# The loads of the spectral phase, moved from two issuing queues to one

## The diff under test

Every load of the forward tables, of the filter's spectrum and of the inverse tables is issued from the gpsimd queue. Before, the odd tables (forward and inverse) and all of the filter's spectrum were issued from the sync queue. The waits, buffers and sizes stay; what stays on the sync queue in this phase is the transposing loads of `kv` and the stores of the weight jobs.

```diff
-    gTF = [bld.dsem(f"p3gTF{i}", ("gpsimd", "sync")[i % 2]) for i in range(TFD)]
-    gKH = [bld.dsem(f"p3gKH{i}", "sync") for i in range(2)]
+    gTF = [bld.dsem(f"p3gTF{i}", "gpsimd") for i in range(TFD)]
+    gKH = [bld.dsem(f"p3gKH{i}", "gpsimd") for i in range(2)]
     TID = 4
-    gTI = [bld.dsem(f"p3gTI{i}", ("gpsimd", "sync")[i % 2]) for i in range(TID)]
+    gTI = [bld.dsem(f"p3gTI{i}", "gpsimd") for i in range(TID)]
...
                     par = gjob % TFD
-                    eng = ("gpsimd", "sync")[par % 2]
+                    eng = "gpsimd"
                     if gjob - TFD >= 0:
                         bld.wait(rec, eng, "T", ld_tok[gjob - TFD])
...
                 if kc >= 2:
-                    bld.wait(rec, "sync", "V", pw_done[kc - 2])
+                    bld.wait(rec, "gpsimd", "V", pw_done[kc - 2])
                 elif gg >= 1:
                     last_same = KC - 1 - ((KC - 1 - kc) % 2)
-                    bld.wait(rec, "sync", "V", pw_prev[last_same])
+                    bld.wait(rec, "gpsimd", "V", pw_prev[last_same])
                 for ri in range(2):
-                    bld.dma(rec, "sync", gKH[kp],
+                    bld.dma(rec, "gpsimd", gKH[kp],
                             Kh[kp][ri][:, :], env["khat_sp"][ri, kc, gg])
...
                     par = gidx % TID
-                    eng = ("gpsimd", "sync")[par % 2]
+                    eng = "gpsimd"
                     if gidx - TID >= 0:
                         bld.wait(rec, eng, "T", inv_mm[gidx - TID])
```

## The program it belongs to

```python
q = einsum('blh,eh->ble', u, Wq) + bq     # k and v likewise
q, k, v = each transposed to (batch, channel, time)
q = dwconv(q, convq_w, convq_b)           # 3 taps; k likewise
kv = k * v
kv_f     = rfft(kv, n=fft_size)
kernel_f = rfft(ssm_kernel, n=fft_size)
y = irfft(kv_f * kernel_f, n=fft_size)[..., :Lq]
y = (y + kv * D_skip) * q
return einsum('blh,eh->ble', transpose(y), Wo) + bo
...
x = x + attn(layernorm(x)) + ffn(layernorm(x))
```

## The kernel as it stood

| | |
|---|---|
| time, median of 2 runs | 6024.67 us |
| profiled execution | 5902.73 us |
| its span, slowest core (core 4) | 5901.2 us |
| TensorE matmul busy | 3636.3 us (62%) |
| VectorE busy | 1403.0 us (24%) |
| GpSimd busy | 507.5 us (9%) |
| DMA moved | 614.48 MB, mean 104 GB/s |
| granted TensorE clock, mean of the 8 cores | 0.816 to 0.853 |

### One profiled run, no edit

One profiled execution on the slowest core, in us unless ns is written; L12 is line 12 of the kernel. 1 busy time (PEld: TensorE's weight loads), 2 busy tenths in 40 slices (PEclk: granted clock), 3 DMA queues, 4 the chain that ended last, 5 costly groups with the idle time before them and its releaser, 6 DMA issues. The chain is left out here.

```text
span 5901.2 us, 52270 instructions; the slowest of 8 cores (5787.4 to 5901.2 us)
## 1 busy us (share of the span) xinstructions
PE 3636.3 (62%) x18322; PEld 1854.6 (31%) x18560; DVE 1403.0 (24%) x2784; ACT 413.6 (7%) x791; POOL 507.5 (9%) x940
## 2 busy tenths in 40 slices
PE   3888833999981602737837746640776666655644
PEld 1333313888870301313313312210322222212211
DVE  0111120544340220031031021220067674011011
ACT  0111101222220100000000000000111110000000
POOL 0000000111111000101101100000000000111111
PEclk9777766999875856968968968875899999988988
DMA  9787876122105004755756846551211111333333
GB/s 185 180 196 186 191 189 107 30 45 43 23 15 86 1 19 113 215 143 161 216 128 176 225 111 187 174 118 37 72 50 50 47 50 39 44 68 69 45 66 67
DMA packets 419134, 614.48 MB, mean 104 GB/s; under 512 B 228928, under 2 KB 300608, under 8 KB 389312
## 3 DMA queue, kind: packets, MB, share of 16 engines
q0 software_dynamic: 110560, 313.67, 26.5%
q1 hardware_dynamic: 308320, 297.46, 17.2%
HBM read 578.90 MB, written 138.94 MB: 122 GB/s over the span
## 5 line engine op out<-in xcount | busy, mean ns | idle before, releaser
L815 PE MATMUL ps<-p_kvg,p_tf 128*128 128x512 bf16 x3199 | 784.3, 405 | 537.4 <-DMA p_kvg<-kv_sp 292.2
L1103 PE MATMUL ps<-p_w,p_a 128*128 128x512 bf16 x2007 | 518.1, 404 | 389.9 <-DMA p_w<-w2T 277.7
L360 PE MATMUL ps<-p_ssm,p_tf 128*128 128x512 bf16 x2133 | 603.1, 453 | 189.7 <-ACT p_kb L377 97.2
L815 PEld LDWEIGHTS ps<-p_kvg,p_tf 128*128 128x128 bf16 x3264 | 330.2, 103 | 991.4 <-issue 668.5
L1047 PE MATMUL ps<-p_xn,p_w 128*128 128x512 bf16 x2007 | 476.9, 389 | 243.6 <-DVE p_u L1061 208.8
L533 PE MATMUL ps<-p_xq,p_wk 128*128 128x256 bf16 x3328 | 393.8, 285 | 183.2 <-DMA p_xq<-xn_sp 183.2
L1103 PEld LDWEIGHTS ps<-p_w,p_a 128*128 128x128 bf16 x2048 | 194.6, 102 | 713.3 <-issue 549.6
L360 PEld LDWEIGHTS ps<-p_ssm,p_tf 128*128 128x128 bf16 x2176 | 241.2, 112 | 551.1 <-issue 550.8
L533 PEld LDWEIGHTS ps<-p_xq,p_wk 128*128 128x128 bf16 x3328 | 339.5, 102 | 235.7 <-issue 183.7
L533 PE MATMUL ps<-p_xq,p_wv 128*128 128x256 bf16 x3328 | 388.1, 283 | 0.0
L1047 PEld LDWEIGHTS ps<-p_xn,p_w 128*128 128x128 bf16 x2048 | 195.7, 99 | 524.8 <-issue 323.0
(11 more groups left out here) (78 smaller groups left out, 2189.4 us busy)
## 6 DMA issues: line engine op xcount, KB each, us to landing
p_tf<-tblf_sp POOLq DMA_DIRECT2D x68, 1024.0 KB, 6.1
p_tf<-tblf_sp SPq DMA_DIRECT2D x68, 1024.0 KB, 6.5
tblf_sp<-p_tf SPq DMA_DIRECT2D x34, 1024.0 KB, 13.9
p_wc<-w_lay POOLq DMA_DIRECT2D x128, 256.0 KB, 7.3
w_bf<-p_wc SPq DMA_DIRECT2D x128, 256.0 KB, 5.3
p_w<-w2T POOLq DMA_DIRECT2D x256, 128.0 KB, 3.2
p_x<-x_slab POOLq DMA_DIRECT2D x26, 1024.0 KB, 10.1
p_tf<-fwd_cos POOLq DMA_DIRECT2D x17, 1024.0 KB, 13.3
```

Of the source, the lines that this page charges most:

```text
L360: return E.matmul(bank(b)[:, :GSZ], tf[par][:, sc * 128:(sc + 1) * 128], ssm_sb[:, sc * D + gg * GSZ:sc * D + gg * GSZ + GSZ], start=(sc = ...
L815: return E.matmul(bank(b)[:, :GSZ], tf[par][:, pc * 128:(pc + 1) * 128], kvg[kp3][:, pc * GSZ:(pc + 1) * GSZ], start=(pc == g.PC0), stop=( ...
L1103: return E.matmul(bank(tc)[:, :EOSZ], a[:, fc * NOWN + tc * 128: fc * NOWN + tc * 128 + 128], w2c[par][:, :], start=(fc == 0), stop=(fc == ...
```

## A guess before measuring

It took TensorE's phase 3 waits for the spectral product (320.1 us) and forward tables (181.0 us) as what the change reaches. 99 + 45 - 34 = 110 us off 6024.67 us: predicted 5915 us, range 5820 to 6040.

## On the chip

Run time went down by 1.9%.

The ratio of the changed kernel's time to that of the kernel before is 0.981, 95% interval 0.9772 to 0.9849: about 114 us off 6024.67 us, 91 to 137 us by the interval. The medians are 5732.94 us (11 runs) and 5959.71 us (10 runs). Most runs of the kernel before, both behind 6024.67 us among them, fell in a slower state that the ratio leaves out, so the gain by the ratio is smaller than the distance of the medians, and 0.981 x 6024.67 = 5910 us is what stands beside the predicted 5915. The kernel got faster; whether by more than 2% is open, since the interval holds 0.98.

What follows compares the result with a forecast made beforehand.

Steps and rivals of the forecast that it cites:

- The pause: Before the spectral multiplications in phase 3: filter loads no longer queue behind the next group's transposing loads, minus 99 us.
- The forward product: Phase 3 waits for forward tables: odd tables no longer wait for the weight job's landing; a quarter of 181.0 us, minus 45.
- The multiplications by the filter's spectrum: Filter loads run beside the transposes, issued by gpsimd while VectorE multiplies: half a microsecond for each of 68 blocks, plus 34 us.
- The inverse tables: Loads for the inverse product in phase 3: they keep four buffers and lose nothing.
- The way to the other side: Phase 3: gpsimd issue held up, 170 us; forward waits grow by half, 90 us; about 6185 us; slower by over 2%: 0.10.

## Review

### Why the prediction was right

**The main cause.** The sync queue issues in order, and two kinds of loads stood in it behind things they had no need of: the filter's spectrum behind 32 transposing loads, the odd forward tables behind the wait for a weight piece to land. Taking them out of that queue is the gain, about 114 us (ratio 0.981, 0.9772 to 0.9849), where 110 us was predicted. Two runs show it from either side: with the filter's loads alone moved, the kernel took 0.9866 of the time before and the pause in front of the spectral multiplications fell from 96.2 us to 0.4 us; with no load moved, but the weight stores and their wait taken to an idle third queue, it took 0.988 and the forward product fell from 949.6 to 870.0 us (means of the 8 cores, four groups). That the sum came within 5 us of the measured gain is in part luck: the pause was right with its reason, but most of the forward product's gain came from a cause the prediction did not have, and the price of the multiplications had no row behind its size.

**The pause: predicted -99 us, measured -95.8 us** (mean of the cores, four groups). This is the time from the end of a group's forward product to VectorE's first multiplication by the filter's spectrum; the prediction had the filter's first loads waiting there behind the transposes. The trace named the wait, its releaser and what stood ahead in the queue, and three groups times 33 us was all that could be won. Right, and shown by the run that moved these loads alone.

**The forward product: predicted -45 us, measured -52.6 us, mostly for another reason.** I argued from shorter waits for tables, a quarter of 181 us, since an odd table stood behind the landing and the store of a weight piece. The landing is shown (a piece landed at 2408.24 us, its store was issued at 2408.30 and the table at 2408.71); the end of the store the table did not wait for. The waits gave only 17 us (23 us on core 2, 185.3 to 162.0). The rest, 39 us, is TensorE's clock: on core 2 the same matmuls were busy 746.7 us in place of 789.6, at a granted clock of 0.95 to 1.00 in place of 0.90 to 0.95. In the kernel before, 24 of the 80 waits lasted 3 us or more (up to 5.9 us), in the changed one 4 of 96, and after a wait of 3.77 us the next matmuls took 318 ns each where those ahead of it took 224 ns. The runs agree: with the filter's loads alone moved the long waits stayed, and so did the clock, at 0.91 to 0.93; with the weight stores on a third queue no wait reached 3 us on that core, and the clock was 0.97 to 1.00. Not the sum of the waits but the slow matmuls that went with the long ones were the larger cost, and the prediction had no term for it; that 45 us came near 52.6 is luck. That the long waits are what brings the clock down is argued from this agreement; no run changed their length alone. The prediction also expected one queue for all tables to give part of the gain back. Part is lost, tables at 162.0 us of waiting on one queue, at 119.3 us on two queues with the weight stores elsewhere; whether by the crowd or by the waits for stores ahead of every table is open.

**The multiplications by the filter's spectrum: predicted +34 us, measured +32.3 us.** The size was right, though the half microsecond for each block was an estimate with no row behind it. Both reasons given, loading beside the transposes and issue by gpsimd, are real. With these loads on the scalar engine's queue the multiplications took 235.8 us, against 249.2 on gpsimd's and 216.9 before (means of the cores): 13.4 us are the gpsimd queue, 18.9 the transposes. The one group without transposes returned to 54.3 us, where it took 54.2 before. Which resource the transposes take from the loads beside them was not tried.

**The inverse tables: predicted no loss; their product gained 9.2 us.** The waits for them fell from 7.3 us to 0.3 us on core 2. I had no term for this, and no run moved these tables alone.

**The way to the other side did not come.** It had gpsimd's issue held up while VectorE multiplies without a pause, 2.5 us for each block, and the waits for tables half as long again. The 136 issues of the filter's loads took 537 to 544 ns each, nearly all in those very stretches, a block's wait came to 0.5 us on average (37.2 us / 68), and the waits for tables fell. The Trainium skill warns of something near it (SBUF — State Buffer, "SBUF: two separate sides"): a DMA issued from gpsimd can appear blocked while VectorE runs an operation in a mode that takes both ports. No such stretching shows in the issues here; no run tells in which mode these multiplications, with two bf16 inputs, ran. What the trace shows is a longer landing: in the last group, with no transposes beside, 2.3 and 2.4 us (the two loads of a pair) against 2.0 and 2.1 on the sync queue. The Trainium skill (DMA: Bandwidth & Descriptors, "Specifications") gives about 1 us to the first byte on gpsimd's path and about 0.6 us on that of sync and scalar; the landing differs here by 0.3 us, the same way.

**What the prediction could not see:** the two parts help each other. With the forward tables alone moved, the pause grew from 94.5 to 120.2 us on core 2, since the transposes started 6.5 us before the end of the first forward product in place of 15.8 us, and the phase lost only 32 us. With the filter's loads alone moved it lost 77.5 us. The whole change took off 128 us there, 19 more than the two together; 7 of these are the inverse product, so about 12 are left for the two parts helping each other.

### What to carry to other kernels

Read each DMA queue as a list in program order and ask of every load what it stands behind; a wait for another job's landing, or a batch of transposes, belongs in a queue that nothing urgent shares. Here an idle third queue for the stores gained more in the forward product (80 us) than merging the loads into one queue (53 us, means of the cores). When waits are taken away on TensorE's path, count the matmuls that ran slow after the long ones, not only the waits: the clock gave 39 us and the waits 17. And read a stage from all cores before splitting its cost: core 2 alone would have put four fifths of the slower multiplications on the transposes, the mean of the cores puts three fifths there.

### What was not expected

GpSimd's issue did not slow down beside VectorE: 537 to 544 ns for each of the 136 issues of the filter's loads, while VectorE multiplied nearly without a pause. Transposing loads slowed plain loads on another queue: with the filter's loads on the scalar queue, a block cost about 0.4 us more in the groups with transposes (181.5 us against 162.7 for 51 blocks, mean of the cores), and next to nothing in the last group, which has none (54.3 us against 54.2 for 17 blocks). On core 2 such a load landed after 3.2 to 4.4 us while the transposes ran and after 2.1 us once they had ended.
